# A transformer block: the FFN's inner dimension in parts of 9, 9 and 4 blocks instead of two halves of 11

## The diff under test

The inner columns are cut into parts of 9, 9 and 4 blocks. The third part's weights (4 of 22 blocks of all three matrices) are no longer quantised in the attention stage: 12 chunks ("late") are loaded, quantised and transposed during the FFN's first 38 units. Until tile 20 a tile has only two units; its sum goes back to `partial_dram`, and its quantised, transposed x to `xq_dram`. From tile 20 on a tile has three units, and the 20 held tiles' third units follow in between, each a group of its own, with x loaded back from DRAM.

```diff
-HU = FI // 2
-HB = HU // 128
+PB = [9, 9, 4]
+OFFB = [0, 9, 18]
+HU = 128 * PB[0]
+UCH = [[(0, 384), (384, 384), (768, 384)], [(0, 384), (384, 384), (768, 384)], [(0, 512)]]
...
-    for _c0, _cw in ((0, 1024), (1024, 1024), (2048, 768)):
+    for _c0, _cw in ((0, 768), (768, 768), (1536, 768)):
         CHUNKS.append(("d", _r, _c0, _cw))
-for _r in range(NIC):
+for _r in range(OFFB[2]):
     CHUNKS.append(("g", _r, 0, 1024))
     CHUNKS.append(("u", _r, 0, 1024))
-CHUNK_END = [min(NCH, NPRO + ((j + 1) * (NCH - NPRO) + 30) // (NTT - 1)) for j in range(NTT)]
+CHUNK_END = [min(NCH, NPRO + ((j + 1) * (NCH - NPRO) + 27) // (NTT - 4)) for j in range(NTT)]
+LATE = [(k, r) for r in range(OFFB[2], NIC) for k in ("g", "u")] + [("d", r) for r in range(0, NKC, 2)]
+NLATE = len(LATE)
+LATE_AT = [2 + 3 * c for c in range(NLATE)]
+NSHORT = 20
+def unit_order():
+    units, n, held = [], 0, list(range(NSHORT))
+    for t in range(NTT):
+        units += [(t, p, n, False) for p in range(2 if t < NSHORT else 3)]
+        n += 1
+        if t >= NSHORT:
+            left = NTT - t
+            for _ in range((len(held) + left - 1) // left):
+                units.append((held.pop(0), 2, n, True))
+                n += 1
+    return units
+LAG = 4
...
# sync queue
-                sync.wait_ge(fill_ev.h, FILL[("p", NTT - 1, 1)] + 1)
-                sync.wait_ge(p_st[0].h, 16 * (NTT // 2))
-                sync.wait_ge(p_st[1].h, 16 * (NTT // 2))
+                sync.wait_ge(pv_pe.h, NTT)
                 for r in range(NKC):
                     wd_tr.inc(sync.dma_start_transpose(
...
+                    for n in range(NG):
+                        if s == G_LAST[n] + LAG + 1:
+                            t = G_TILE[n]
+                            dst = partial_dram if t < NSHORT and not G_HELD[n] else out
+                            sync.wait_ge(resid.h, 2 * (n + 1))
+                            ost[n % 2].inc(sync.dma_start(out=dst[128 * t:128 * (t + 1), :], in_=pp[n % 2][:]), 16)
...
+                    for n in range(2, NG):
+                        if s == G_LAST[n - 2] + LAG + 2:
+                            t = G_TILE[n]
+                            sync.wait_ge(ost[n % 2].h, 16 * (n // 2))
...
+                            pld[n % 2].inc(sync.dma_start(out=pp[n % 2][:],
+                                                          in_=partial_dram[128 * t:128 * (t + 1), :]), 16)
...
# VectorE, inside the FFN's loop over units
+                    for c in range(NLATE):
+                        if s == LATE_AT[c]:
+                            l_pre(c)
+                        if s == LATE_AT[c] + 1:
+                            l_divide(c)
+                        if s == LATE_AT[c] + 2:
+                            l_post(c)
```

More of the change, by code:

```diff
@@ L73 @@
 NPRO = 11
-CHUNK_END = [min(NCH, NPRO + ((j + 1) * (NCH - NPRO) + 30) // (NTT - 1)) for j in range(NTT)]
+CHUNK_END = [min(NCH, NPRO + ((j + 1) * (NCH - NPRO) + 27) // (NTT - 4)) for j in range(NTT)]
[14 more added lines that the diff above has]
+    return units
+UNITS = unit_order()
+NU = len(UNITS)
+NG = UNITS[-1][2] + 1
+FIRST_OF = [next(i for i, e in enumerate(UNITS) if e[0] == t) for t in range(NTT)]
+LAST_OF = [max(i for i, e in enumerate(UNITS) if e[0] == t and not e[3]) for t in range(NTT)]
+G_START = [next(i for i, e in enumerate(UNITS) if e[2] == n) for n in range(NG)]
+G_LAST = [max(i for i, e in enumerate(UNITS) if e[2] == n) for n in range(NG)]
+G_TILE = [UNITS[i][0] for i in G_LAST]
+G_HELD = [UNITS[i][3] for i in G_LAST]
+COL = [sum(len(UCH[e[1]]) for e in UNITS[:i]) for i in range(NU + 1)]
+HELD_AT = [i for i, e in enumerate(UNITS) if e[3]]
+LAG = 4
 def slot_chunks(j):
@@ L173, in build_nc @@
     O_W0 = BASE
-    O_W1 = O_W0 + 45056
-    O_D = O_W1 + 45056
-    O_Q = O_D + 45056
+    O_W1 = O_W0 + 36864
+    O_D = O_W1 + 36864
+    O_L = O_D + 36864
+    O_Q = O_L + 24576
     O_P = O_Q + 16384
@@ L228, in build_nc @@
     sexp = [ra.place(f"sexp{i}", [128, 1024], BF16) for i in range(2)]
[L229 to L232, removed]
     vst.append(ra.place("vst3", [128, HP, 65], BF16))
-    rkx = Region(O_D, O_Q)
+    xnTk = [Region(O_L, O_L + 8192).place("xnTk0", [128, NKC, 512], BF16),
+            ra.place("xnTk1", [128, NKC, 512], BF16)]
+    rl = Region(O_L, O_Q)
+    po = [rl.place(f"po{i}", [128, D], F32) for i in range(2)]
+    ktst[0] = Region(rl.at, rl.at + 8192).place("ktst0", [128, NSEG, HP, 64], BF16)
+    atk = [rl.place(f"atk{i}", [128, PVG * 64], BF16) for i in range(2)]
+    atT = [rl.place(f"atT{i}", [128, NKC, 128], BF16) for i in range(2)]
+    rkx = Region(O_D, O_L)
     mri = rkx.place("mri", [2, D], I32)
@@ L279, in build_nc @@
     xki = rq.place("xki", [128, D], I16)
+    xqH = [Region(rq.at + 2048 * i, O_P).place(f"xqH{i}", [128, NKC, 128], BF16) for i in range(2)]
+    lrow = rq.place("lrow", [128, D], F32)
     hki = rp.place("hki", [128, HU], I16)
+    lc = rp.place("lc", [128, D], U16)
     rh = Region(O_R + 4096, O_R + 8192)
@@ L284, in build_nc @@
     hsc = [rh.place(f"hsc{i}", [128, NB], F32) for i in range(2)]
+    lki = rh.place("lki", [128, D], I16)
+    lam = rh.place("lam", [128, 64], F32)
+    lrc = rh.place("lrc", [128, 64], F32)
+    lsc = rh.place("lsc", [128, 64], F32)
     rb = Region(O_R + 20480, O_END)
@@ L287, in build_nc @@
     hc = [rb.place(f"hc{i}", [128, HU], U16) for i in range(2)]
-    hqT = [rb.place(f"hqT{i}", [128, HB, 128], BF16) for i in range(3)]
+    hqT = [rb.place(f"hqT{i}", [128, PB[0], 128], BF16) for i in range(3)]
+    hqT.append(rp.place("hqT3", [128, PB[0], 128], BF16))
     assert rb.at <= FREE
@@ L341, in build_nc @@
         xqt = [mksem(f"xqt{i}") for i in range(2)]
-        hqt = [mksem(f"hqt{i}") for i in range(3)]
+        hqt = [mksem(f"hqt{i}") for i in range(4)]
+        xq_st = [mksem(f"xq_st{i}") for i in range(2)]
+        xqh = [mksem(f"xqh{i}") for i in range(2)]
+        l_ld, l_am, l_sc, l_rc, l_v, l_k, l_vh, l_rnd, l_out, l_tr = [
+            mksem("l_" + n) for n in ("ld", "am", "sc", "rc", "v", "k", "vh", "rnd", "out", "tr")]
         gate_done, up_done, down_u = mksem("gate_done"), mksem("up_done"), mksem("down_u")
@@ L350, in build_nc @@
         resid = mksem("resid")
-        NU = 2 * NTT
-        UCH = [(0, 512), (512, 512), (1024, 384)]
+        late_trs = [0]
+        for _k, _r in LATE:
+            late_trs.append(late_trs[-1] + (2 if _k == "d" else 1))
+        add_count = [sum(1 for m in range(n + 1) if m % 2 == n % 2 and not G_HELD[m]) for n in range(NG)]
         moved = lambda c: 16 * (c // 2 + 1)
@@ L410, in _ @@
                             w_tr[b % 2].inc(sync.dma_start_transpose(
-                                out=dst[:, :, 128 * (r % HB):128 * (r % HB + 1)],
+                                out=dst[:, :, 128 * (r % PB[0]):128 * (r % PB[0] + 1)],
                                 in_=wc[b % 2][:].bitcast(BF16)), 16)
-                    if c in (NCH - 6, NCH - 4):
-                        t = (c - (NCH - 6)) // 2
+                    if c in (NCH - 1, NCH + 1):
+                        t = (c - (NCH - 1)) // 2
                         sync.wait_ge(ln_ap.h, len(NORM))
@@ L440, in _ @@
                 for r in range(2):
+                    sync.wait_ge(p_st[r].h, 16)
                     pld[r].inc(sync.dma_start(out=pp[r][:], in_=partial_dram[128 * r:128 * (r + 1), :]), 16)
[L443 to L446, removed]
+                for s in range(0, NU + 7):
+                    for t in range(4, NTT):
+                        if s == FIRST_OF[t - 3] + 1:
@@ L459, in _ @@
                     u = s - 2
                     if 0 <= u < NU:
+                        p = UNITS[u][1]
                         sync.wait_ge(h_out.h, u + 1)
[L462 to L467, removed]
+                        if u >= 4:
+                            sync.wait_ge(down_u.h, u - 3)
@@ L468, in _ @@
+                        hqt[u % 4].inc(sync.dma_start_transpose(
+                            out=hqT[u % 4][:, 0:PB[p], :], in_=hc[u % 2][:, 0:128 * PB[p]].bitcast(BF16)), 16)
+                    for t in range(2, NTT):
+                        if s == FIRST_OF[t - 1]:
                             sync.wait_ge(x_out.h, t + 1)
-                            sync.wait_ge(up_done.h, 6 * (t - 1))
+                            sync.wait_ge(up_done.h, COL[LAST_OF[t - 2] + 1])
+                            if t - 2 < NSHORT:
+                                sync.wait_ge(xq_st[t % 2].h, 16 * (t // 2))
@@ L470, in _ @@
                             xqt[t % 2].inc(sync.dma_start_transpose(out=xqT[t % 2][:],
                                                                     in_=xc[t % 2][:].bitcast(BF16)), 16)
-                sync.wait_ge(ost[0].h, 16 * (NTT // 2))
-                sync.wait_ge(ost[1].h, 16 * (NTT // 2))
+                    for c in range(NLATE):
+                        kind, r = LATE[c]
+                        if s == LATE_AT[c] - 1:
+                            if c == 0:
```

(199 more changed lines are left out.)

50 lines of the change are left out of this document (22 added, 28 removed).

## The computation

```python
xn = _layernorm(x, axis=-1)                       # x: (16, 2048, 1024)
x = x + hilbert_attention(xn, Wqkv, bqkv, Wproj, bproj, mapping) + ffn(xn, w_gate, w_up, w_down)

def fp4_quant_dequant(x):                         # blocks of 16 along the last dimension
    scale = max(max(abs(block)) / 6, 1e-12)
    q = _GRID[searchsorted(_MID, abs(x / scale))] * sign(x) * scale

def fp4_linear(x, w):
    return einsum('bsk,nk->bsn', fp4_quant_dequant(x), fp4_quant_dequant(w))

def ffn(x, w_gate, w_up, w_down):                 # inner dimension 2816 = 22 blocks of 128
    h = silu(fp4_linear(x, w_gate)) * fp4_linear(x, w_up)
    return fp4_linear(h, w_down)
```

## The kernel as it stood

| what | value |
|---|---|
| timed runs | 1743.67 us median of 3 (1558.74 to 1751.35) |
| profiled execution, its time | 1561.1 us |
| profiled execution, span of the slowest core | 1559.5 us (cores 1542.7 to 1559.5) |
| busy over the span | PE 86%, DVE 76%, ACT 55%, POOL 24% |
| 300 to 600 us (attention steps), mean busy | PE 76%, DVE 90%, ACT 70%, DMA engines 86%, granted clock 0.92 to 0.96 |
| 600 to 700 us (change of stage) | PE 83%, DVE 60%, granted clock 0.88 |
| 950 to 1350 us (FFN) | PE 99.5%, DVE 77%, ACT 53%, DMA engines 49%, granted clock 1.00 |
| PE matmuls, 950 to 1050 us | 484 (a tile has 140) |

### Profiler output for the unedited kernel

One profiled execution on the slowest core, in us unless ns is written; L12 is line 12 of the kernel. 1 busy time (PEld: TensorE's weight loads), 2 busy tenths in 40 slices (PEclk: granted clock), 3 DMA queues, 4 the chain that ended last, 5 costly groups with the idle time before them and its releaser, 6 DMA issues.

```text
span 1559.5 us, 26833 instructions; the slowest of 8 cores (1542.7 to 1559.5 us)
## 1 busy us (share of the span) xinstructions
PE 1334.0 (86%) x9038; PEld 703.3 (45%) x9169; DVE 1179.1 (76%) x1505; ACT 862.2 (55%) x1114; POOL 372.9 (24%) x421
## 2 busy tenths in 40 slices
PE   1643688788687777979999999999999999999997
PEld 0312455455455544434444444444444444444443
DVE  4437787899989897568787787777777877877755
ACT  3435676777677765445545545555555455455542
POOL 6223344455444421011111111112111011111100
PEclk9866799999899998989999999999999999999999
DMA  9967556889989775864535545545446354454343
GB/s 196 215 179 171 160 197 208 208 220 211 216 208 219 195 200 126 165 140 116 122 94 113 113 101 118 114 102 109 107 105 121 94 117 120 96 112 113 89 89 95
DMA packets 255454, 225.96 MB, mean 145 GB/s; under 512 B 202964, under 2 KB 210772, under 8 KB 255320
## 3 DMA queue, kind: packets, MB, share of 16 engines
q1 hardware_dynamic: 222880, 140.02, 37.7%
q0 software_dynamic: 20640, 63.06, 19.1%
q10 hardware_dynamic: 11800, 21.17, 4.0%
HBM read 139.76 MB, written 44.08 MB: 118 GB/s over the span
## 4 chain that ended last, share of the span: by engine, by line
PE 61%; DMA 13%; issue 9%; ACT 6%; DVE 5%; SPq 3%; POOL 1%; ACTq 1%; DVEq 0%; POOLq 0%
PE acc L841 19%; PE psPV L822 18%; PE psS L813 13%; PE psT L813 5%; DMA wrow<-wg 4%; DMA wrow<-wu 3%; DMA xgk<-xin,xidx 3%; PE acc L688 2%; SPq L435 2%; ACT wki L852 2%; PE acc L742 2%; DMA kd<-ktst 1%; DVE wc L1126 1%; SPq L410 1%; PE acc L661 1%
## 5 line engine op out<-in xcount | busy, mean ns | idle before, releaser
L822 PE MATMUL psPV<-wuT,xqT 128*128 128x512 bf16 (+1 forms) x1493 | 330.0, 361 | 2.3
L841 PE MATMUL acc<-wdT,hqT 128*128 128x512 bf16 x1366 | 311.1, 381 | 18.6 <-DMA hqT<-hc 14.7
L813 PE MATMUL psS<-wgT,xqT 128*128 128x512 bf16 x1024 | 242.0, 379 | 0.0
L822 PEld LDWEIGHTS psPV<-wuT,xqT 128*128 128x128 bf16 x1536 | 150.0, 98 | 154.3
L841 PEld LDWEIGHTS acc<-wdT,hqT 128*128 128x128 bf16 x1408 | 137.8, 98 | 178.8 <-issue 20.9
L688 PE MATMUL acc<-xnT,Wq_sb 128*128 128x256 bf16 x1024 | 137.0, 300 | 73.9 <-ACT po L939 63.1
L1084 ACT COPY su<-psPV 128x512 f32<-128x512 f32 (+1 forms) x192 | 105.6, 550 | 153.2 <-PE psPV L822 150.4
L619 POOL DMA_DIRECT2D pp<-xin x32 | 34.0, 1062 | 630.1 <-DMA pp<-partial_dram 629.9
L688 PEld LDWEIGHTS acc<-xnT,Wq_sb 128*128 128x128 bf16 x1024 | 107.9, 107 | 108.6 <-issue 86.9
L813 PEld LDWEIGHTS psS<-wgT,xqT 128*128 128x128 bf16 x1024 | 99.9, 98 | 120.5
L1062 ACT ACTIVATE hki<-sg 128x1408 int16<-128x1408 f32 x64 | 87.7, 1370 | 92.6 <-DVE sg L1369 92.6
(11 more groups left out here) (107 smaller groups left out, 1974.5 us busy)
## 6 DMA issues: line engine op xcount, KB each, us to landing
partial_dram<-po ACTq DMA_DIRECT2D x32, 512.0 KB, 7.3
xb<-xin SPq DMA_DIRECT2D x32, 512.0 KB, 3.8
pp<-partial_dram SPq DMA_DIRECT2D x32, 512.0 KB, 3.8
pp<-xin POOLq DMA_DIRECT2D x32, 512.0 KB, 5.6
out<-pp SPq DMA_DIRECT2D x32, 512.0 KB, 2.7
wrow<-wg SPq DMA_DIRECT2D x22, 512.0 KB, 7.8
wrow<-wu SPq DMA_DIRECT2D x22, 512.0 KB, 7.5
wrow<-wd SPq DMA_DIRECT2D x16, 512.0 KB, 6.7
```

Source lines behind the costliest of these rows:

```text
L813: m = pe.matmul(psG[g % 3][:, 0:iw], xqT[t % 2][:, k, :], wgT[half][:, k, i0:i0 + iw], start=(k == 0), stop=(k == NKC - 1))
L822: m = pe.matmul(psV[g % 3][:, 0:iw], xqT[t % 2][:, k, :], wuT[half][:, k, i0:i0 + iw], start=(k == 0), stop=(k == NKC - 1))
L841: m = pe.matmul(psD[oc], hqT[u % 3][:, k, :], wdT[:, HB * half + k, 512 * oc:512 * (oc + 1)], start=(half == 0 and k == 0), stop=(half == ...
```

## Forecast, written ahead of the run

It took VectorE to limit the attention stage, until about 610 us, and TensorE to be full from 700 us. Gains of 48 us and costs of 19 us gave 1559 - 48 + 19 = 1530 us, range 1490 to 1578.

## Measured

Slower: a run takes 4.2% more time than it did.

The changed kernel is slower: 1.0415 times the time of before, interval 1.0389 to 1.0441. The profiled execution has a span of 1619.4 us on its slowest core, and 1604.0 to 1619.4 over the eight.

What follows compares the result with a forecast made beforehand.

Steps and rivals of the forecast that it cites:

- the term for the last 12 tiles: FFN's last 12 tiles: 4-block units with extra loads and stores follow each other every 5 us; 9 us added.
- The strongest way to the other side: FFN: nearly full VectorE and short units' pp reloads stall TensorE 3 us a tile, lower its clock; 1595 us; slower 0.11.
- Late chunks inside the FFN: First 20 FFN tiles: 12 chunks, some 55 us, keep VectorE busy 22.6 of 23.7 us; 7 us of stalls added.
- Attention stage: Attention: about 43 us of VectorE's chunk work leaves, counted as 30 us won; fewer bytes at the start give 3 us.
- Change of stage: Attention to FFN: down weights' transposes no longer wait for the last projection; 11 of 12.0 us waiting for hqT won.
- A smaller last unit: End of the kernel: a smaller last unit shortens the tail by 4 us.
- narrower matmul pieces: FFN matmuls: columns stay the same, 384-column pieces add about 3 us of overhead.

## Afterwards

### Why the prediction was wrong

The forecast was 1530 us, a gain of 29; it became a loss of 4.15%, some 65 us. The step that failed is the term for the last 12 tiles, where tiles have three units and the held third units run in between: 9 us were added for them, and the late issue of one DMA a tile there cost some 65.

- **The main cause, mis-sized by the forecast.** It put 9 us on the last 12 tiles, "the 4-block units and their extra loads and stores follow each other every 5 us". The late issue of one reload a tile cost about seven times that. The forecast priced the transfers but not the place of each in SyncE's order. A tile with two held units uses three residual buffers within three units but has two to use in turn, so the second held group's buffer must be stored and reloaded in between. The reload stood in SyncE's order one unit late, behind an h transpose that waits for VectorE: stored at 1185.3 us, reload issued at 1198.2. TensorE stood 5.4 to 6.2 us for the residual add that needs this reload, at seven tiles. With that single issue moved one unit earlier and all work and traffic kept, the kernel ran at 0.9995 of before instead of 1.0415: the place of one DMA in a queue is worth as much as the whole measured loss.
- **The strongest way to the other side named the right place, at a third of the price per tile.** The forecast also gave a way to a slower kernel, with a chance of 0.11 for slower: VectorE nearly full and residual buffers stored and reloaded within two units stall TensorE by 3 us a tile and lower its clock, 1595 us. The buffers and the clock were right, the nearly full VectorE was not. The period of a tile was 47.9 us against 38.9 us of matmuls, 9 us more. Part of that is the clock: behind a stall of 5.5 us the granted clock was 0.59 of full (1204 to 1210 us; between the levels of 1.2 and 2.4 GHz), and 18 matmuls took 6.59 us instead of 4.05.

  The Trainium skill, in "TensorE: Matmul & The Clock Gate", section "HAM oscillation — how this bites in real kernels", describes a kernel whose clock falls back at every wait for a DMA. The trace agrees: behind each of the seven stalls, in which the residual add waits for the reload, the 18 matmuls took 6.07 to 6.68 us.
- **VectorE as the suspect in that stretch.** It was 65% busy there. Cutting its work on the 4-block units to an eighth left the kernel at 1.0431 of before. Counting busy time could not find this loss: TensorE was busy 84 to 87% and every other engine less, and the path went VectorE, queue, DMA, VectorE, TensorE.
- **Late chunks inside the FFN.** The forecast gave 7 us of stalls with VectorE busy for 22.6 of 23.7 us. VectorE was 96% busy from 700 to 1000 us, and TensorE 99 to 100%. Nothing was lost there.
- **Attention stage.** 33 us were counted, 30 of them out of 43 us of VectorE's work on weight chunks that leave the stage; the first FFN matmul came 23 us earlier by the median of the cores. The work that left was larger than counted (VectorE's passes on chunks took 262 us, 315 before), the gain smaller. The reason given for counting less than the whole was right but too weak: VectorE waited for the scores, 27.5 us from 300 to 600 us against 8.9, in the last steps, which have no chunks, but also in earlier ones.
- **Change of stage.** 11 us were to be won by no longer waiting for the last projection. SyncE's block of eight w_down transposes did start sooner, 7.4 to 7.7 us behind the first FFN matmul instead of 11.8 to 13.7, but it still takes 29 to 33 us. The wait moved: a down product now runs four units behind instead of three, so the third tile's gate product comes ahead of the first down product, and on one core (core 0) TensorE was through with the first two tiles' gate and up products 35 us after the first FFN matmul, 42 us before. So it stood for the transposed x of the third tile (median 16.0 us), whose transpose is issued behind the block, instead of for the first transposed h (10.6). With two of the eight issued later, on top of the earlier reload, that wait fell from 17.6 to 10.0 us.
- **The small terms.** A smaller last unit was to shorten the tail by 4 us. From the last gate and up matmuls to the end it was 29.3 us, 29.8 before; with the earlier reload it was 23.5, so this gain was there and the late reloads hid it. For narrower matmul pieces 3 us were added; a tile's matmuls took 28.6 us (23.4 and 5.2) against 28.5 before, about 2 us in 32 tiles.

The account, by medians over the cores: 613.8 - 590.4 = 23 us won ahead of the FFN; the FFN, from its first matmul to the end, grew from 939.0 to 1024.3 us, by 85. With the reload issued one unit earlier it takes 960.8 us, so the reload's place is 64 of these, and 22 are left: 7 are the longer wait at the change of stage (17.6 us in that run, against 10.6), some 17 the periods of the tiles with two held units, which stay at 41.4 us against 38.9 us of matmuls, and 6 come off in the tail; some 4 are not placed. That is why the kernel with the earlier reload breaks even instead of reaching 1530 us.

### What to carry to other kernels

When work is cut into shorter pieces, go through each queue that issues DMAs in order and ask what every issue stands behind: a transfer whose buffer is free can still be late because the entry ahead of it waits for another engine. With two buffers in turn, lay store, reload and use of one buffer along the shortest run of pieces that will occur, not the average one. A stall of TensorE can cost more than its length: here 5.4 to 6.2 us of standing were followed by 2.0 to 2.6 us lost on 18 matmuls at the lower clock.

### What was not expected of the hardware

The eight transposes of w_down from DRAM (128 x 2304, bf16) took SyncE 32 us to issue on the core shown, 3.3 to 6.3 us each, whereas an h transpose from SBUF (128 x 1152 or less) mostly took 1.2 to 1.4 us and a plain load 0.5 us; so a block of them holds a queue far longer than a row of the other transfers would. TensorE stayed at 99 to 100% for 300 us beside a VectorE that was 96% busy.
